# Attentions 0 to 2: two buffers for the split q and k, their transposes ahead of the output projection, and in attention 1 the copy of v on ACT

## The chip, the cores and the metric

The kernel runs on one core of a Trainium2 chip. The metric is the device time in microseconds (us) of one execution, as the median of several; lower is better. PE is TensorE, DVE VectorE, ACT ScalarE, POOL GpSimd and SP SyncE.

## What is computed

Four layers, each an attention and a feed-forward part, with residual sums, on 16 batch elements of 128 tokens by 128 channels. The change touches the three softmax attentions with 16 heads of 8 channels; the reference has them as the inner attention of the first feed-forward part, the cross attention of layer 1 and that of layer 2. The kernel calls them attentions 0, 1 and 2. In essence:

```python
# attention 0 (causal), 1 (keys from a context), 2 (context, with an additive mask)
h = layernorm(x)
q = (h @ wq).reshape(b, t, 16, 8);  k = (src @ wk).reshape(b, t, 16, 8);  v = (src @ wv).reshape(b, t, 16, 8)
scores = einsum('bqhd,bkhd->bhqk', q, k) / sqrt(8)        # masked
ctx = einsum('bhqk,bkhd->bqhd', softmax(scores), v).reshape(b, t, 128)
x = x + ctx @ wo + bo
```

Behind each of the three stands a routed mixture of experts, whose rows are scattered to memory and gathered back. A fourth attention with 64 channels a head and a dense feed-forward part end the kernel; the change does not touch them.

## The kernel before, in words

Each engine has its own program, written by hand, and they meet only at semaphores: `wait(engine, semaphore, count)` ahead of an instruction, `.then_inc(semaphore, 1)` behind one. An attention is a pipeline over the 16 batch elements. `pipeline` calls each engine's `body(s)` for steps s = -4 to 16; in a step s the engine works on several elements at once: `s` itself, `a = s+1`, `nx = s+2`, `n3 = s+3`, `st = s+4` and `pr = s-1`. So the order of the lines in `body` is the order of each engine's queue, and an engine whose next instruction waits holds back all that stands behind it.

The way of one element through the engines:

- DVE and ACT compute its layernorm (L528, L371, L373, L552; in attention 0 L545 and L549). PE transposes it (L179, `transpose_x`), ACT keeps the result (L388, `keep_xT`), PE projects it to q, k and v (L187, or L190 and L191, `project`), DVE takes them from PSUM into `K.qkv`, which has two buffers (L562 and L563, or L565 and L567, `keep_qkv`; semaphores `kv_done` and `q_done`).
- POOL splits k and then q into bf16 parts, so that bf16 products give close to f32 precision: `split_k` and `split_q` write `K.ks` and `K.qs`, four instructions each by the helper `split` and its `copy` (L699, 384 elements; L464; L699, 256 elements; L466), and in attentions 1 and 2 one more for the key mask (L707). There is one buffer of each, so `split_k(n3)` waits for `kt_ready` and `split_q(n3)` for `qt_ready` of the element before, that is, until PE has transposed it. Between the two POOL copies v of `nx` into `K.vaug` (`keep_v`, also L699, 128 elements), which waits until all products with v of the element two before are done (`pv_done`).
- PE transposes q and k, eight pieces each (L200 `transpose_q`, L208 `transpose_k`), ACT copies q's out of PSUM (L393), and ACT (attentions 1 and 2, L397) or DVE (attention 0, L572) copies k's.
- PE forms the scores in rows (L234, with masks L217 in attention 0) for their maximum, which DVE takes (L586; in attention 2 L580) and splits (L594 to L598, `split_max`, semaphore `m3_ready`). PE transposes the maximum (L243, `transpose_max`), ACT keeps it (L401). PE forms the scores in columns (L255, with masks L217 in attentions 0 and 2), subtracts the maximum (L264), ACT takes the exponentials (L407), PE multiplies with v (L276, `probs_v`).
- ACT copies the heads (L411), PE transposes them (L286), DVE divides by the sum (L606, L608), PE transposes again (L294), ACT keeps it (L415), PE multiplies by the output weights (L301, `out_project`), DVE adds the bias (L618, `residual`, semaphore `y_done`); `transpose_max` of the next step waits for `y_done`, since it writes the same bank. In attention 1 DVE adds the sum to x itself (L626), otherwise POOL does, behind `split_q` (L733, L734, L736).

In attention 1 POOL also starts two indirect DMAs a step that fetch rows of the expert part before (L492, `fetch_pair`), for elements 4 to 15 in its steps -4 to 7, behind `split_q`; DVE adds the rows four steps later (L500).

PE's queue in a step ends with these calls, so:

```python
# attn_pe
        if pr.exists():
            out_project(pr)
        ...
        if nx.exists():
            transpose_q(nx)
            transpose_k(nx)
        if s.exists():
            probs_v(s, 2)
            probs_v(s, 3)
```

## Time and profile before

| | |
|---|---|
| median of 3 runs | 1179.03 us (1175.23 to 1181.37) |
| the profiled execution: its time, its span | 1175.09 us, 1173.3 us |
| busy, share of the span | PE 78%, PE weight load 57%, DVE 64%, ACT 54%, POOL 56% |
| chain that ended last, by engine | PE 44%, DVE 15%, POOL 15%, issue 11%, ACT 9%, DMA 2% |
| attention 0, in the span | about 97 to 258 us |
| attention 1 | about 369 to 518 us |
| attention 2 | about 593 to 759 us |

The shares of busy time are averages over stages with different limits, so they do not tell what bounds one attention; that is read from a stretch of each. A profiled row gives an instruction's start in the span, its duration, the engine, the line, and in brackets how long its engine had been idle and who released it. Matmul ends are modelled, and a matmul row that covers several instructions gives the time from the first start to the last end.

### The profile page before, as it was taken

Reading aid. Unit: us, or ns where it says so; the run is one execution under the profiler, and the core shown is the slowest. Engines: PE = TensorE matmul, PEld = TensorE weight load, DVE = VectorE, ACT = ScalarE, POOL = GpSimd, SP = SyncE. Lnnn points to the kernel's source line nnn. Section 1 sums busy time; section 2 is a strip of 40 time slices with the busy share of each in tenths; the row PEclk is TensorE's granted clock in tenths of the full one; section 3 lists DMA queues with packets and bytes.
Section 4 is the critical chain, followed back from the end, with each engine's and each line's share of the span. In section 5 each row is a group of like instructions: output and inputs, shape, how many; then the busy total and the mean of one; then the engine's idle time right before and its main releaser. Section 6 shows DMA issues by size and latency. Waiting matters only on the chain.

```text
span 1173.3 us, 30812 instructions
## 1 busy us (share of the span) xinstructions
PE 913.1 (78%) x9301; PEld 669.2 (57%) x9301; DVE 747.5 (64%) x2735; ACT 630.9 (54%) x1915; POOL 662.8 (56%) x904
## 2 busy tenths in 40 slices
PE   2645999860993888866948999759578999999868
PEld 1522556540992555646826666559245666666657
DVE  5854877862343777853447677734568777777754
ACT  2742666530552677742425666424266878787753
POOL 3754576547666888645485667355564555455510
PEclk9986999975996799977958999869789999999989
DMA  3073000001226000002270000012100000000001
GB/s 116 18 307 132 3 0 0 1 26 49 73 83 217 26 26 23 4 26 62 63 289 13 8 9 3 18 51 67 45 21 6 10 9 4 9 9 8 1 2 36
DMA packets 50354, 54.90 MB, mean 47 GB/s; under 512 B 7248, under 2 KB 43600, under 8 KB 49232
## 3 DMA queue, kind: packets, MB, share of 16 engines
q1 hardware_dynamic: 39840, 29.01, 7.8%
q10 hardware_dynamic: 6320, 16.30, 3.7%
q0 software_dynamic: 4096, 8.40, 2.2%
q8 instruction: 48, 0.79, 0.3%
q14 instruction: 50, 0.41, 0.1%
HBM read 34.02 MB, written 19.66 MB: 46 GB/s over the span
## 4 chain that ended last, share of the span: by engine, by line
PE 44%; DVE 15%; POOL 15%; issue 11%; ACT 9%; DMA 2%; SPq 1%; ACTq 1%; POOLq 0%; DVEq 0%
PE bank L1483 7%; PE bank L1039 6%; PE bank L1049 5%; ACT shared L1613 4%; PE bank L217 3%; PE bank L1502 3%; POOL rows_in L1368 3%; DVE shared L580 3%; PE bank L276 2%; POOL qs L699 2%; POOL ks L699 2%; PE bank L1511 2%; POOL grouped L508 2%; PE bank L286 1%; DVE ss L1706 1%
## 5 line engine op out<-in xcount | busy, mean ns | idle before, releaser
L407 ACT ACTIVATE shared<-bank 128x512 f32<-128x512 f32 x192 | 104.2, 595 | 47.0 <-PE bank L264 45.0
L1381 POOL TENSOR_TENSOR shared<-early,one 128x512 f32<-128x512 f32 x85 | 88.2, 1040 | 68.5 <-PE bank L1039 68.5
L1797 POOL TENSOR_TENSOR shared<-shared,rec 128x512 f32<-128x512 f32 x64 | 78.7, 1246 | 74.5 <-DVE rec L1691 74.5
L1613 ACT ACTIVATE shared<-bank,m 128x128 f32<-128x128 f32 x256 | 90.8, 381 | 50.8 <-DVE m L1686 50.7
L586 DVE TENSOR_REDUCE m<-bank 128x4 f32<-128x512 f32 x128 | 82.0, 682 | 35.8 <-PE bank L234 35.4
L699 POOL TENSOR_TENSOR ks<-qkv,one 128x384 bf16<-128x384 f32 x96 | 69.5, 724 | 50.4 <-PE bank L208 31.4
L1791 POOL TENSOR_TENSOR early<-early 128x1024 f32<-128x1024 f32 x32 | 60.8, 1901 | 63.2 <-ACT early L1590 63.1
L580 DVE CUSTOM_DVE_ANT_0 shared<-bank,amf 128x128 bf16<-128x128 f32 x256 | 56.7, 286 | 30.4 <-issue 30.4
L699 POOL TENSOR_TENSOR qs<-qkv,one 128x384 bf16<-128x384 f32 x96 | 69.1, 720 | 3.8
L276 PE MATMUL bank<-shared,vaug 128*32 128x128 f32 x1536 | 63.5, 283 | 0.3 <-ACT shared L407 0.3
L1325 DVE TENSOR_SCALAR shared<-bank,b1s 128x128 f32<-128x128 f32 x92 | 28.0, 346 | 50.7 <-PE bank L1039 50.7
L393 ACT COPY shared<-bank 128x1024 bf16<-128x1024 bf16 x48 | 48.5, 1010 | 20.3 <-PE bank L200 20.2
L1613 ACT ACTIVATION_READ_ACCUMULATOR shared<-bank,m 128x1 f32 x256 | 56.3, 220 | 0.0
L1686 DVE TENSOR_REDUCE m<-bank 128x4 f32<-128x512 f32 x64 | 41.2, 685 | 20.4 <-PE bank L1502 20.2
L234 PE MATMUL bank<-shared 64*128 64x128 bf16 x768 | 40.2, 227 | 16.7 <-ACT shared L397 6.6
L1511 PE MATMUL bank<-consts,shared 128*128 128x128 f32 x256 | 38.8, 282 | 18.2 <-POOL shared L1797 18.2
L1696 DVE COPY w<-bank 128x512 f32<-128x512 f32 x64 | 42.9, 688 | 13.9 <-PE bank L1511 12.7
L1039 PE MATMUL bank<-early,shared 128*128 128x128 f32 x368 | 51.7, 286 | 0.0
L234 PEld LDWEIGHTS bank<-shared 64*128 64x128 bf16 x768 | 23.5, 97 | 46.8 <-issue 28.3
L179 PE MATMUL bank<-consts,xn 128*128 128x128 f32 x48 | 17.1, 357 | 42.5 <-DVE xn L549 16.1
L1049 PE MATMUL bank<-w,shared 128*128 x368 | 48.9, 276 | 0.2
L1368 POOL DMA_INDIRECT rows_in<-early,slot x32 | 31.2, 974 | 31.2 <-DVE slot L1271 22.7
(349 smaller groups left out, 2805.0 us busy)
## 6 DMA issues: line engine op xcount, KB each, us to landing
rows_in<-w SPq DMA_DIRECT2D x4, 2048.0 KB, 14.5
rows_in<-shared SPq DMA_DIRECT2D x85, 64.0 KB, 1.6
ctx<-in_ctxT SPq DMA_DIRECT2D x64, 64.0 KB, 1.8
early<-in_w ACTq DMA_DIRECT2D x2, 2048.0 KB
w<-in_w ACTq DMA_DIRECT2D x2, 2048.0 KB
early<-in_w ACTq DMA_DIRECT2D x3, 1024.0 KB, 17.9
early<-rows_in SPq DMA_DIRECT2D x46, 64.0 KB, 1.8
extra<-rows_in SPq DMA_DIRECT2D x39, 64.0 KB, 1.7
```

Source lines behind the costliest of these rows:

```text
L276: mm = nc.tensor.matmul(K.pO[32 * a:32 * a + 32, u * T:(u + 1) * T], K.vaug[:, s.par, unit_head(u, a), :], K.pt[:, u % 2, a * T:(a + 1) * ...
L407: nc.scalar.activation(K.pt[:, u % 2, :], K.pC[u % 2][:, :], ACT.Exp).then_inc(K.exp_done, 1)
L580: op = nc.vector.tensor_tensor_reduce(K.masked[:, u, a, :], K.pS[u % 2][:, a * T:(a + 1) * T], K.amf[:, 0, :], 1.0, 3.0 * NEG, ALU.add, AL ...
L586: nc.vector.reduce_max(unit_max(K, u), K.pS[u % 2][:, :].rearrange("p (a k) -> p a k", a=G), AX.X).then_inc(K.smax_done, 1)
L699: return nc.gpsimd.tensor_tensor(out, x, one.to_broadcast(list(x.shape)), ALU.mult)
L1039: mm = nc.tensor.matmul(hidden_bank(K, j, hb), K.w1t[:, j % 2, hb * T:(hb + 1) * T], F.xtT[:, j % 2, :], start=True, stop=True)
L1049: mm = nc.tensor.matmul(K.pY[j % 2][:, 0:D], K.th[:, j % 2, hb, :], one_of(F.w3, e, hb), start=(hb == 0), stop=(hb == F.blocks - 1))
L1368: nc.gpsimd.indirect_dma_start(K.rows_in, bass.IndirectOffsetOnAxis(ap=slot[:, b:b + 1].bitcast(U32), axis=0), K.ffn[kind].rx[:, b, :], No ...
L1381: nc.gpsimd.tensor_tensor(K.w1t[:, j % 2, :], F.w1[:, bass.ds(e, 1), :].rearrange("p a n -> p (a n)"), K.one[:, :].to_broadcast([D, 4 * T] ...
L1483: op = nc.tensor.matmul(free(f"{'QKV'[which]}{half}")[:, :], src, K.w3qkv[:, which, half * 512:(half + 1) * 512], start=True, stop=True)
L1613: op = nc.scalar.activation(K.pt[:, u % 2, a * T:(a + 1) * T], K.pS[u % 2][:, a * T:(a + 1) * T], ACT.Exp, bias=K.m[:, h:h + 1], accum_out ...
L1797: nc.gpsimd.tensor_tensor(p, p, K.rec[:, 4 * u:4 * u + 4].unsqueeze(2).to_broadcast([T, 4, T]), ALU.mult).then_inc(K.p3_ready.sem, 1)
```

## The change

`K.qs` and `K.ks` get a second buffer, chosen by the parity of the element. `split_k` and `split_q` then wait for the transposes of the element two before instead of one before. PE calls `transpose_q(nx)` and `transpose_k(nx)` ahead of `out_project(pr)`. In attention 1 `keep_v(nx)` leaves POOL's queue and stands in ACT's behind `keep_kT(nx)`, as a plain copy with the same waits. The set-up clears both buffers. Lines of the changed kernel below L347 are up to 9 higher than before.

```diff
@@ -197,7 +197,7 @@
         wait(pe, K.kv_done, k0 + (s + 2).within())
         wait(pe, K.q_done, k0 + (s + 2).within())
         for j in range(H // 2):
-            mm = nc.tensor.transpose(K.pPb[:, j * T:(j + 1) * T], K.qs[:, j * 128:(j + 1) * 128], K.identb[:, :])
+            mm = nc.tensor.transpose(K.pPb[:, j * T:(j + 1) * T], K.qs[:, s.par, j * 128:(j + 1) * 128], K.identb[:, :])
         mm.then_inc(K.qt_ready, 1)
 
     def transpose_k(s):
@@ -205,7 +205,7 @@
         wait(pe, K.xT_done, k0 + (s + 2).within())
         wait(pe, K.oT_done, k0 + (s + -2).within())
         for j in range(H // 2):
-            mm = nc.tensor.transpose(K.pTb[:, j * T:(j + 1) * T], K.ks[:, j * 128:(j + 1) * 128], K.identb[:, :])
+            mm = nc.tensor.transpose(K.pTb[:, j * T:(j + 1) * T], K.ks[:, s.par, j * 128:(j + 1) * 128], K.identb[:, :])
         mm.then_inc(K.kt_ready, 1)
 
     def mask(bank, causal):
@@ -344,15 +344,15 @@
         if s.exists():
             col_scores(s, 1)
             subtract_max(s, 1)
+        if nx.exists():
+            transpose_q(nx)
+            transpose_k(nx)
         if pr.exists():
             out_project(pr)
         if s.static() and s.c == B - 2:
             route_logits(nc, pe, K, lay, 1)
         if s.static() and s.c == B - 1:
             route_logits(nc, pe, K, lay, 2)
-        if nx.exists():
-            transpose_q(nx)
-            transpose_k(nx)
         if s.exists():
             probs_v(s, 2)
             probs_v(s, 3)
@@ -395,6 +395,13 @@
     def keep_kT(s):
         wait(act, K.kt_ready, s.n + k0 + 1)
         nc.scalar.copy(K.kt[:, s.par, :, :].rearrange("p j q -> p (j q)"), K.pTb[:, 0:8 * T]).then_inc(K.kt_done, 1)
+
+    def keep_v(s):
+        k = s.n + k0
+        wait(act, K.kv_done, k + 1)
+        wait(act, K.pv_done, 4 * (k - 1))
+        nc.scalar.copy(K.vaug[:, s.par, :, 0:HD],
+                       K.qkv[:, s.par, 2 * D:3 * D].rearrange("p (h d) -> p h d", h=H)).then_inc(K.v_done, 1)
 
     def keep_mT(s):
         wait(act, K.mT_ready, s.n + k0 + 1)
@@ -448,6 +455,8 @@
             keep_qT(nx)
         if lay and nx.exists():
             keep_kT(nx)
+        if lay == 1 and nx.exists():
+            keep_v(nx)
         if s.static() and s.c == B - 4:
             route_rstd(nc, act, K, lay, 0)
             route_rstd(nc, act, K, lay, 1)
@@ -701,12 +710,12 @@
     def split_k(s):
         k = s.n + k0
         wait(pool, K.kv_done, k + 1)
-        wait(pool, K.kt_ready, k)
+        wait(pool, K.kt_ready, k - 1)
         if lay:
 
-            nc.gpsimd.tensor_copy(K.ks[:, :].rearrange("p (h c) -> p h c", h=H)[:, :, 6 * HD],
+            nc.gpsimd.tensor_copy(K.ks[:, s.par, :].rearrange("p (h c) -> p h c", h=H)[:, :, 6 * HD],
                                   batch(K.pcol[lay], s.n).to_broadcast([T, H]))
-        kb = K.ks[:, :].rearrange("p (h b w d) -> p h b w d", h=H, b=4, w=2)
+        kb = K.ks[:, s.par, :].rearrange("p (h b w d) -> p h b w d", h=H, b=4, w=2)
         c = Chain(pool, K.ksplit_step, k, 3)
         split(c, nc.gpsimd, copy, K.ks_ready, K.qkv[:, s.par, D:2 * D], kb[:, :, 0:3, 0, :], kb[:, :, 0:2, 1, :],
               kb[:, :, 2, 1, :])
@@ -714,8 +723,8 @@
     def split_q(s):
         k = s.n + k0
         wait(pool, K.q_done, k + 1)
-        wait(pool, K.qt_ready, k)
-        q = K.qs[:, :].rearrange("p (h b d) -> p h b d", h=H, b=8)
+        wait(pool, K.qt_ready, k - 1)
+        q = K.qs[:, s.par, :].rearrange("p (h b d) -> p h b d", h=H, b=8)
         c = Chain(pool, K.qsplit_step, k, 3)
         split(c, nc.gpsimd, copy, K.qs_ready, K.qkv[:, s.par, 0:D], q[:, :, 3:6, :], q[:, :, 0:2, :], q[:, :, 2, :])
 
@@ -739,7 +748,7 @@
         nx, n3, pr = s + 2, s + 3, s + -1
         if n3.exists():
             split_k(n3)
-        if nx.exists():
+        if lay != 1 and nx.exists():
             keep_v(nx)
         if n3.exists():
             split_q(n3)
@@ -2003,8 +2012,8 @@
     nc.vector.memset(K.linv[:, :, :], 1.0)
     nc.vector.memset(K.m3[:, :], 0.0)
     nc.vector.memset(K.oneh[:, :, :], 0.0)
-    nc.vector.memset(K.ks[:, :], 0.0)
-    nc.vector.memset(K.qs[:, :], 0.0).then_inc(K.set_step, 1)
+    nc.vector.memset(K.ks[:, :, :], 0.0)
+    nc.vector.memset(K.qs[:, :, :], 0.0).then_inc(K.set_step, 1)
     dve.wait_ge(K.consts_loaded, 16)
     nc.vector.tensor_copy(K.identb[:, :], const("ident"))
     nc.vector.tensor_copy(K.identr[:, :], const("ident"))
@@ -2026,7 +2035,7 @@
     nc.vector.tensor_scalar(K.pcol[1][:, :, 0], K.mcol[:, 0, :], 1.0, -NEG, ALU.subtract, ALU.mult)
     nc.vector.tensor_scalar(K.pcol[2][:, :, 0], K.mcol[:, 1, :], NEG, 2.0, ALU.mult, ALU.mult)
     dve.wait_ge(K.set_step, 1)
-    nc.vector.memset(K.qs[:, :].rearrange("p (h c) -> p h c", h=H)[:, :, 6 * HD], 1.0)
+    nc.vector.memset(K.qs[:, :, :].rearrange("p n (h c) -> p (n h) c", h=H)[:, :, 6 * HD], 1.0)
 
     z, t = K.row("scale0"), K.sp
     c = Chain(dve, K.sp_step, 0, 11)
@@ -2169,7 +2178,7 @@
 
         K.ctx, K.ctx_v, K.xT = sb("ctx", [D, 2, T]), sb("ctx_v", [D, 2, T]), sb("xT", [D, 2, T])
         K.xn, K.qkv = sb("xn", [T, D]), sb("qkv", [T, 2, 3 * D])
-        K.qs, K.ks = sb("qs", [T, H * 64], BF16), sb("ks", [T, H * 64], BF16)
+        K.qs, K.ks = sb("qs", [T, 2, H * 64], BF16), sb("ks", [T, 2, H * 64], BF16)
         K.qt = shared[:, 0:1024].bitcast(BF16).rearrange("p (c j q) -> p c j q", c=2, j=8)
         K.kt = shared[:, 1024:2048].bitcast(BF16).rearrange("p (c j q) -> p c j q", c=2, j=8)
         K.heads, K.vaug, K.pt = sb("heads", [128, 4 * T]), sb("vaug", [T, 2, H, 32]), shared[:, 2048:3072].rearrange("p (c n) -> p c n", c=2)
```

PE, one step in the middle of attention 1. L264 subtracts the maximum of scores, L301 is the output projection, L200 and L208 are the transposes of q and k, L276 the products with v, L243 the transpose of the maximum in the next step. Before:

```order
L294 MATMUL bank<-consts,on 128x128
L255 MATMUL bank<-shared 128x128 x8
L264 MATMUL bank<-mT,sel 128x128 x8
L301 MATMUL bank<-attn_w,oT 128x128
L87 REGISTER_ALU
L200 MATMUL bank<-identb,qs 128x128 x8
L208 MATMUL bank<-identb,ks 128x128 x8
L87 REGISTER_ALU
L276 MATMUL bank<-shared,vaug 32x128 x4
L87 REGISTER_ALU
L276 MATMUL bank<-shared,vaug 32x128 x4
```

With the change:

```order
L294 MATMUL bank<-consts,on 128x128
L255 MATMUL bank<-shared 128x128 x8
L264 MATMUL bank<-mT,sel 128x128 x8
L87 REGISTER_ALU
L200 MATMUL bank<-identb,qs 128x128 x8
L208 MATMUL bank<-identb,ks 128x128 x8
L301 MATMUL bank<-attn_w,oT 128x128
L87 REGISTER_ALU
L276 MATMUL bank<-shared,vaug 32x128 x4
L87 REGISTER_ALU
L276 MATMUL bank<-shared,vaug 32x128 x4
```

The output projection moved behind the sixteen transposes; nothing else on PE moved, in any of the three attentions.

POOL, one step in the middle of attention 1, from the split of k on. Before:

```order
L464 TENSOR_TENSOR qkv<-qkv,qs 128x128 [waits qsplit_step]
L699 TENSOR_TENSOR qs<-qkv,one 128x16x16 [waits qsplit_step]
L466 TENSOR_TENSOR qs<-qkv,qs 128x16x8 [waits qsplit_step]
L492 DMA grouped<-rows_in,slot 128x128 [waits y_taken]
L492 DMA extra<-rows_in,extra 128x128
L707 CAST ks<-pcol 128x16 [waits kt_ready,kv_done]
L699 TENSOR_TENSOR ks<-qkv,one 128x16x3x8
L464 TENSOR_TENSOR qkv<-qkv,ks 128x128 [waits ksplit_step]
L699 TENSOR_TENSOR ks<-qkv,one 128x16x2x8 [waits ksplit_step]
L466 TENSOR_TENSOR ks<-qkv,ks 128x16x8 [waits ksplit_step]
L699 TENSOR_TENSOR vaug<-qkv,one 128x16x8 [waits pv_done,kv_done]
L699 TENSOR_TENSOR qs<-qkv,one 128x16x24 [waits qt_ready,q_done]
```

With the change (L699 is now L708, L464 L473, L466 L475, L492 L501, L707 L716):

```order
L708 TENSOR_TENSOR qs<-qkv,one 128x16x16 [waits qsplit_step]
L475 TENSOR_TENSOR qs<-qkv,qs 128x16x8 [waits qsplit_step]
L501 DMA grouped<-rows_in,slot 128x128 [waits y_taken]
L501 DMA extra<-rows_in,extra 128x128
L716 CAST ks<-pcol 128x16 [waits kt_ready,kv_done]
L708 TENSOR_TENSOR ks<-qkv,one 128x16x3x8
L473 TENSOR_TENSOR qkv<-qkv,ks 128x128 [waits ksplit_step]
L708 TENSOR_TENSOR ks<-qkv,one 128x16x2x8 [waits ksplit_step]
L475 TENSOR_TENSOR ks<-qkv,ks 128x16x8 [waits ksplit_step]
L708 TENSOR_TENSOR qs<-qkv,one 128x16x24 [waits qt_ready,q_done]
L473 TENSOR_TENSOR qkv<-qkv,qs 128x128 [waits qsplit_step]
L708 TENSOR_TENSOR qs<-qkv,one 128x16x16 [waits qsplit_step]
```

The copy of v is gone from between the two splits. In attentions 0 and 2 it stays there, with its wait for `pv_done`.

ACT, the end of one step and the start of the next in attention 1 (L407 exponential, L393 and L397 copies of q and k, L401 of the maximum, L411 of the heads, L388 of x). Before:

```order
L407 ACTIVATE shared<-bank 128x512 [waits pv_done]
L87 REGISTER_ALU [waits c_ready]
L407 ACTIVATE shared<-bank 128x512 [waits pv_done]
L393 COPY shared<-bank 128x1024 [waits qt_ready]
L397 COPY shared<-bank 128x1024 [waits kt_ready]
L140 REGISTER_ALU
L140 COMPARE_AND_BRANCH
L401 COPY mT<-bank 128x128 [waits mT_ready]
```

With the change (L401 is now L408, L407 L414, L411 L418):

```order
L414 ACTIVATE shared<-bank 128x512 [waits pv_done]
L87 REGISTER_ALU [waits c_ready]
L414 ACTIVATE shared<-bank 128x512 [waits pv_done]
L393 COPY shared<-bank 128x1024 [waits qt_ready]
L397 COPY shared<-bank 128x1024 [waits kt_ready]
L87 REGISTER_ALU [waits kv_done]
L403 COPY vaug<-qkv 128x16x8 [waits pv_done]
L140 REGISTER_ALU
L140 COMPARE_AND_BRANCH
L408 COPY mT<-bank 128x128 [waits mT_ready]
```

The copy of v stands between that of k and that of the maximum.

## Rows read from the trace of the kernel before

**Rows 1.** Windows of attentions 1, 1, 0, 2: busy PE, PEld, DVE, ACT, POOL; clock.
```profile
396.37:461.00 64.63, 53.29 (x898) 37.26 (x897) 50.96 (x162) 48.16 (x100) 57.21 (x99) 1.00 0.09 27
461.00:490.00 29.00, 25.54 (x436) 18.37 (x436) 24.78 (x80) 21.97 (x47) 21.51 (x43) 1.00 0.03 8
129.00:220.00 91.00, 90.64 (x1291) 54.74 (x1294) 71.53 (x232) 58.68 (x144) 63.44 (x121) 1.00 0.00 1
640.00:725.00 85.00, 83.99 (x1170) 59.16 (x1169) 59.80 (x484) 56.41 (x118) 53.77 (x108) 0.98 0.02 7
```

**Rows 2.** The chain of waits, 425 to 450 us: shares by line, then pieces.
```profile
by line: POOL qs L699 19.5%; POOL ks L699 16.1%; issue 13.3%; POOL qkv L464 12.3%; POOL grouped L492 12.0%; POOL extra L492 11.3%; POOL qs L466 5.1%; POOL vaug L699 4.8%; POOL ks L707 3.2%; POOL ks L466 2.1%; POOLq L87 0.4%
...
429.09 0.27 POOL ks L707
...
431.74 0.40 POOL vaug L699
...
437.03 0.27 POOL ks L707
```

**Rows 3.** Timeline of PE in one step of attention 1: start, duration, [idle, releaser].
```profile
434.68 0.62 PE L200 MATMUL bank<-identb,qs 128*128 128x128 bf16 x8 [0.75 <-POOL qs L466]
...
437.50 0.40 PE L234 MATMUL bank<-shared 64*128 64x128 bf16 x8 [0.54 <-ACT shared L397]
```

**Rows 4.** Timeline, attention 1 after its last fetch.
```profile
474.63 0.26 POOL L707 CAST ks<-pcol 128x16 bf16<-128x16 f32 x1 [1.38 <-PE bank L208]
...
474.96 0.85 DVE L552 TENSOR_SCALAR xn<-x,mv,rs 128x128 f32<-128x128 f32 x1
...
475.17 1.05 ACT L397 COPY shared<-bank 128x1024 bf16<-128x1024 bf16 x1
...
476.46 0.40 PE L234 MATMUL bank<-shared 64*128 64x128 bf16 x8 [0.90 <-ACT shared L397]
...
477.15 0.27 ACT L388 COPY xT<-bank 128x128 f32<-128x128 f32 x1 [0.28 <-PE bank L179]
```

**Rows 5.** Timeline, one step of attention 0.
```profile
161.42 0.49 PE L301 MATMUL bank<-attn_w,oT 128*128 128x128 f32 x2
...
161.74 0.61 PE L200 MATMUL bank<-identb,qs 128*128 128x128 bf16 x8
...
162.11 0.29 DVE L618 TENSOR_TENSOR yb<-bank,rows 128x128 f32<-128x128 f32 x1
...
162.96 0.83 POOL L699 TENSOR_TENSOR ks<-qkv,one 128x384 bf16<-128x384 f32 x1 [1.74 <-PE bank L208]
...
163.42 0.23 PE L243 MATMUL bank<-identb,m 128*128 128x128 bf16 x1
...
164.40 0.60 PE L217 MATMUL bank<-causalb,identb 128*128 128x512 bf16 x2
```

**Rows 6.** Timeline, one step of attention 2.
```profile
691.79 0.41 DVE L565 TENSOR_TENSOR qkv<-bank,rows 128x256 f32<-128x256 f32 x1
...
693.67 0.49 PE L301 MATMUL bank<-attn_w,oT 128*128 128x128 f32 x2
...
694.89 0.28 DVE L618 TENSOR_TENSOR yb<-bank,rows 128x128 f32<-128x128 f32 x1
...
695.22 0.32 POOL L707 CAST ks<-pcol 128x16 bf16 x1 [2.53 <-PE bank L208]
...
695.56 0.23 PE L243 MATMUL bank<-identb,m 128*128 128x128 bf16 x1
```

**Rows 7.** Timeline, start of attention 0: DVE beside POOL.
```profile
112.34 0.83 POOL L699 TENSOR_TENSOR ks<-qkv,one 128x384 bf16<-128x384 f32 x1 [2.31 <-PE bank L208]
...
112.53 0.68 DVE L595 SCALAR_TENSOR_TENSOR mr<-m 128x16 f32<-128x16 f32 x1
```

**Rows 8.** DVE L595 by source line: duration ns min/median/max.
```profile
L595 DVE SCALAR_TENSOR_TENSOR mr<-m x48: 174/176/681, 112.5 to 743.9; 128x16 f32<-128x16 f32 x48
```

**Rows 9.** Timeline, set-up: DVE's wait for the constants.
```profile
7.37 0.23 DVE L2009 CAST identb<-consts 128x128 bf16<-128x128 f32 x1 [4.12 <-DMA consts<-in_consts]
```

## The prediction

> **What bounds the kernel now.** The shares of busy time on the profile's page say little, since four attentions and three expert parts follow one another; I read a window of each of the three attentions that the change touches, then who ends the waits in each.
>
> In attention 1, from 396.37 to 461 us, POOL is busy for 57.21 of 64.63 us and PE for 53.29 [rows 1]. The chain of waits from 425 to 450 us holds nothing but POOL and short issue gaps, no other engine; one round of it, from one key mask (L707) to the next, takes 437.03 - 429.09 = 7.94 us, and 0.40 of it is the copy of v [rows 2]. PE stands 0.75 us a step at the transpose of q (L200) until POOL has split it [rows 3]. So here POOL's own work is the limit: two splits, a copy of v and two indirect DMAs. After the last fetch this ends: POOL waits 1.38 us for PE's transpose of k (L208), and PE waits 0.90 us at the row scores (L234) for ACT's copy of k [rows 4].
>
> In attention 0 PE is busy for 90.64 of 91 us, in attention 2 for 83.99 of 85, at a granted clock of 1.00 and 0.98, which is 2.4 GHz all but throughout [rows 1]. POOL does wait for PE there, 1.74 us [rows 5] and 2.53 us [rows 6] a step, and those are the waits that the second buffers take away. But PE, the full engine, does not wait for POOL. A wait of an engine that nobody waits for is worth nothing.
>
> **The change, part by part.** The sum is made against the profiled execution, 1175.09 us.
>
> *Copy of v off POOL (attention 1).* POOL's chain runs unbroken from the split of element 0 to that of element 11, behind which it waits again. The copies of v of elements 0 to 10 stand in it, 11 of them: 11 x 0.40 = **-4.4 us** [rows 2]. It cannot give more there, since POOL's other work stays, and gives that much only if PE can go at 7.94 - 0.40 = 7.54 us a step; its wait of 0.75 us [rows 3] says that it can.
>
> *The same copy on ACT.* It is a 128x128 copy. The nearest row on ACT, the same size out of PSUM, takes 0.27 us [rows 4]; the other bound is POOL's 0.40 [rows 2]. I take 0.3. It stands behind the copy of k, so the row scores that wait for k are not touched; what is queued behind it is the copy of the maximum, that of the heads and that of x. PE needs the maximum only behind the eight matmuls of L234, 0.40 us [rows 4], and a transpose of x, and these wait for the copy of k just ahead; so 0.3 us late is about in time: 0 us, and if that cover is gone 0.3 a step over some 13 steps, 4 us in all. The Trainium skill, page "VectorE: DVE Perf Modes", section on the TRN2 errata, gives a ScalarE copy of 128 elements out of SBUF 350 cycles where the specification says 149, from which an estimate of 0.29 us follows; no row before shows such a copy, and by it the term would stay 0.
>
> *Second buffers.* Worth 0 by themselves: in attention 1's bound part POOL never reaches L707 before the transpose is done (no idle time ahead of it in the chain [rows 2]), elsewhere nobody waits for it. The two larger clears at the start, each another half microsecond, lie in the 4.12 us that DVE waits for its constants [rows 9]: 0.
>
> *What the second buffers trigger.* Now POOL starts its split as soon as DVE has q, k and v out of PSUM. In attention 2 that is 691.79 + 0.41 = 692.20 instead of 695.22 [rows 6], so the split of k falls on DVE's split of the maximum and its residual. The trace shows what that does. At 112.34 POOL ran 0.83 us, to 113.17; DVE's L595, begun at 112.53, ended at 113.21, in 0.68 us [rows 7] where its median is 0.176 [rows 8]. L552 took 0.85 us at 474.96 for the same reason [rows 4]. So a DVE instruction that works in SBUF waits until POOL's running one has ended.
>
> *Output projection behind the transposes.* No work is added on PE. L200 starts 0.32 us behind L301 now [rows 5, 6]; the sixteen transposes, put ahead, each eight 0.61 us long with some 0.14 of the last's end hidden by what follows, make the pair 0.94 us long and L301 that much later. DVE's residual L618 waits for it, and the next step's L243 waits for L618, since both use one PSUM bank. Attention 0: L301 would end near 162.90, L618 would run 162.95 to 163.24, and L243 starts at 163.42 anyway [rows 5]: 0.1 us to spare. Behind L618 stands DVE's copy of k, which would end near 163.9; PE asks for it at 164.40 [rows 5]. Attention 2: L301 to 695.15, L618 to 695.48, L243 at 695.56 [rows 6]: 0.03 us to spare, and POOL's split can hold up the DVE instructions ahead of L618. Bounds: no less than 0 a step, as PE has no idle time to win, and no more than about 0.35, which is L618 behind three held-up instructions. For attention 2 I take 0.1 a step over 11 steps, **+1.1 us**, nearer to the low bound since L618 itself reads PSUM and is not held up; for attention 0 I take 0, bounds 0 and 0.3.
>
> *Attention 1, the same two effects.* PE has 0.75 us to spare a step, so a later L618 costs nothing. But L618, L552 and the sums L500 now come about 1.1 us later and fall on POOL's L707, which ends only behind such a DVE instruction (0.32 us in [rows 6], 0.27 in [rows 2]): 9 steps x 0.06 = **+0.5 us** on the chain. In the four steps after the last fetch POOL's split lies on DVE's chain, and L552 or L500 held up as in [rows 4] (0.85 for 0.34) can delay the row maximum: bounds 0 and 0.5 a step, I take 0.25: **+1.0 us**.
>
> Fill and drain: 0. POOL is not what is waited for at the start of attentions 0 and 2, and where no `nx` exists the order is unchanged.
>
> **Sum:** -4.4 + 1.1 + 0.5 + 1.0 = **-1.8 us**, so 1173.3 us for an execution such as the profiled one. That one lies 3.9 us under the median of the three runs, 1179.03; the mean of all four is 1177.7. I carry the difference to that mean: 1177.7 - 1.8 = **1175.9 us**.
>
> **Rivals.** *Slower by collisions.* The place is the DVE queue between the split of the maximum and L618. If every held-up instruction reaches PE, attention 2 pays 0.35 x 11 = 3.9, attention 0 0.3 x 11 = 3.3, the steps after the last fetch 4 x 0.5 = 2.0, and with -4.4 + 0.5 the sum is +5.3; a little more (0.4 a step in attention 0, whose queue has two more such instructions) makes +6.4: 1184.1 us. It decides once L618 ends more than 0.1 us later than worked out. For it speaks the spare time of 0.03 us; against it, that L618 reads PSUM and that POOL pauses behind the split of k, waiting to copy v. The Trainium skill, page "SBUF — State Buffer", section "Who interferes with whom", says that VectorE and GpSimd share a port pair as an exclusive lock, for VectorE instructions with two SBUF inputs or in a 2-port mode, and that the one that starts first blocks the other wholly. By that rule the trace agrees (0.68 for 0.18), and it speaks against having POOL run ahead into DVE's work.
>
> *More is won.* If the hand-over between PE and POOL, not POOL's work, sets attention 1's pace, the earlier transposes also win PE's wait: 9 x 0.75 = 6.8 us [rows 3], 1170.9 us. Against it speaks that the chain shows no wait of POOL for PE.
>
> *Nothing.* The copy on ACT makes PE late by what POOL saves: 1177.7 us. It needs ACT to be the limit at 7.54 us a step, and ACT is busy 48.16 of 64.63 us [rows 1], 5.9 us a step, 6.2 with v. Attention 1's free steps, though, are bound by ACT's copies [rows 4].
>
> **How the numbers follow.** Forecast 0.58, collisions 0.14, more 0.13, nothing 0.15. Low end: the lowest base shown, 1175.1, less 5.5 (the full 4.4, a microsecond of unseen gain): 1169.6. High end: the median, 1179.0, and +2.5, where the collisions of attention 2 alone outweigh the gain: 1181.5; only the full collisions lie beyond. What measurement can tell from no change is 0.5%, 5.9 us. Forecast and nothing lie within it; faster takes the rival above and some of the forecast's spread, 0.19; slower takes the collisions and a little, 0.15; 0.66 is left.
>
> **What would show it.** Right: in attention 1 the chain between fetches is still POOL alone, with a round of 7.5 to 7.6 us, and PE still waits at L200; ACT's copy of v takes 0.3 us; POOL's waits for L208 are gone in attentions 0 and 2, whose steps keep their length within 0.1 us. Collisions: L595, L596 or L598 take 0.3 us or more there and L243 waits for L618. Wrong: a round of 7.1 us or less in attention 1, or a wait for ACT's copy of the maximum.

## The result, and the profile after

The changed kernel takes 1186.05 us (median of 8 runs, 1181.39 to 1189.34), the kernel before 1178.37 us on the same chip (8 runs, 1175.1 to 1184.57). The ratio is 1.0059, with an interval of 1.0032 to 1.0085: slower, by a little over half a percent, where 1175.9 us and no measurable change was forecast. The profiled execution took 1188.95 us, its span is 1187.1 us. Two single executions that were disturbed, one of e11 (1214.70 us) and one of e12 (4561.19 us), are left out of the medians below.

Below line 347 of the changed kernel the code lies up to 9 lines lower: L699, L707, L595, L618, L552 and L464 are now L708, L716, L604, L627, L561 and L473. PE's lines are unchanged. "After" below is the changed kernel.

Four windows of the kernel after answer to [rows 1]: attention 1 between fetches, behind them, attention 0, attention 2. Columns: window, its length, busy us of PE, PEld, DVE, ACT, POOL with the instructions, granted clock, DMA share, GB/s.

```profile
404.00:469.00 65.00, 54.68 (x921) 38.07 (x919) 61.17 (x165) 50.39 (x112) 57.17 (x93) 1.00 0.10 27
469.00:500.00 31.00, 24.95 (x432) 17.62 (x431) 29.70 (x92) 23.21 (x53) 21.84 (x42) 1.00 0.02 5
131.00:222.00 91.00, 90.22 (x1280) 53.88 (x1278) 78.63 (x231) 59.09 (x143) 65.65 (x123) 1.00 0.00 1
654.00:739.00 85.00, 82.79 (x1188) 58.19 (x1186) 65.46 (x499) 56.33 (x118) 56.61 (x113) 1.00 0.02 7
```

The steady parts of attentions 0 and 2 are nearly as before: PE is busy for 90.22 of 91 us in attention 0 (90.64 before), and for 82.79 of 85 in attention 2 (83.99). DVE is what changed: 78.63 us against 71.53 in attention 0, for the same work.

The chain of waits of the kernel after, 433 to 458 us, answers to [rows 2]: shares by line, then pieces (start, duration).

```profile
by line: POOL qs L708 19.3%; POOL ks L708 16.1%; POOL grouped L501 16.0%; issue 12.3%; POOL qkv L473 12.1%; POOL extra L501 11.3%; POOL qs L475 6.8%; POOL ks L475 5.1%; POOL ks L716 3.2%; POOLq L87 0.5%
...
436.00 0.27 POOL ks L716
436.27 0.73 POOL ks L708
437.00 0.07 issue
437.07 0.57 POOL qkv L473
...
443.71 0.27 POOL ks L716
```

POOL alone, still, and without the copy of v: a round of 443.71 - 436.00 = 7.71 us where it was 7.94.

So the steady steps lose nothing that explains 8 us. Most of the loss is at the **ends**, as the attentions drain and the routing of the expert layer comes in. I measure an attention from the first to the last copy of its projected heads on ACT (the tile oT, one a step). That copy by source line, three windows, of the kernel before and then of the kernel after (duration ns, first and last start in us):

```profile
L415 ACT COPY oT<-bank x16: 265/265/266, 127.9 to 253.9; 128x128 f32<-128x128 f32 x16
L415 ACT COPY oT<-bank x16: 265/265/265, 401.9 to 516.9; 128x128 f32<-128x128 f32 x16
L415 ACT COPY oT<-bank x16: 265/265/267, 628.3 to 757.6; 128x128 f32<-128x128 f32 x16
```
```profile
L422 ACT COPY oT<-bank x16: 266/266/267, 129.9 to 262.8; 128x128 f32<-128x128 f32 x16
L422 ACT COPY oT<-bank x16: 266/266/267, 409.6 to 529.8; 128x128 f32<-128x128 f32 x16
L422 ACT COPY oT<-bank x16: 266/266/267, 642.5 to 771.1; 128x128 f32<-128x128 f32 x16
```

Attention 0 goes from 126.0 to 132.9 us, attention 1 from 115.0 to 120.2, attention 2 from 129.3 to 128.6. Between these copies the first eleven steps sum to 89.8 and 90.4 us in attention 0, to 85.1 and 84.1 in attention 1; the last four to 36.2 and 42.5 in attention 0, to 29.9 and 36.1 in attention 1. That is 6.3 and 6.2 us in eight steps, in which not one instruction was added. Their windows in the kernel after (the last four steps of attentions 0 and 1, in part):

```profile
229.00:238.00 9.00, 7.08 (x94) 4.00 (x94) 6.86 (x26) 2.48 (x5) 1.26 (x3) 0.88 0.01 2
238.00:255.00 17.00, 16.48 (x123) 11.14 (x123) 8.10 (x29) 6.96 (x16) 0.94 (x2) 0.50 0.01 2
...
511.00:525.00 14.00, 14.00 (x127) 10.41 (x125) 6.08 (x23) 5.54 (x12) 0.00 (x0) 0.51 0.01 1
```

For 17 us in attention 0, and for 14 in attention 1, the granted clock is 0.50, the lower of TensorE's two levels, 1.2 GHz. PE is then full with a third fewer matmuls (123 in 17 us; the kernel before ran 170 in the 16 us from 238 to 254, at 1.00).

### The profile page after: what moved, and what is told of

It is laid out like the page before. It is cut to its first block, busy times and chain, and to the rows that moved or that the text cites. A ratio compares the mean times of both kernels' runs of the same rounds, so it can differ in the third digit from the quotient of the medians.

```text
span 1187.1 us, 30805 instructions
## 1 busy us (share of the span) xinstructions
PE 925.5 (78%) x9301; PEld 675.9 (57%) x9301; DVE 776.2 (65%) x2735; ACT 634.8 (53%) x1931; POOL 660.3 (56%) x888
## 4 chain that ended last, share of the span: by engine, by line
PE 45%; DVE 17%; POOL 13%; issue 10%; ACT 9%; DMA 3%; SPq 1%; ACTq 1%; POOLq 0%; DVEq 0%
PE bank L1492 7%; PE bank L1048 6%; PE bank L1058 5%; ACT shared L1622 4%; PE bank L217 3%; PE bank L1511 3%; POOL rows_in L1377 3%; DVE shared L589 2%; PE bank L276 2%; PE bank L1520 2%; POOL qs L708 2%; POOL ks L708 1%; PE bank L286 1%; DVE ss L1715 1%; PE bank L187 1%
## 5 line engine op out<-in xcount | busy, mean ns | idle before, releaser
L414 ACT ACTIVATE shared<-bank 128x512 f32<-128x512 f32 x192 | 104.3, 595 | 49.5 <-PE bank L264 46.8
L595 DVE TENSOR_REDUCE m<-bank 128x4 f32<-128x512 f32 x128 | 82.1, 683 | 17.4 <-PE bank L234 16.9
L708 POOL TENSOR_TENSOR ks<-qkv,one 128x384 bf16<-128x384 f32 x96 | 69.3, 721 | 33.6 <-DVE qkv L571 29.7
L708 POOL TENSOR_TENSOR qs<-qkv,one 128x384 bf16<-128x384 f32 x96 | 70.0, 729 | 3.8
L276 PE MATMUL bank<-shared,vaug 128*32 128x128 f32 x1536 | 65.6, 291 | 0.3 <-ACT shared L414 0.3
L393 ACT COPY shared<-bank 128x1024 bf16<-128x1024 bf16 x48 | 48.5, 1011 | 14.4 <-PE bank L200 14.4
L1520 PE MATMUL bank<-consts,shared 128*128 128x128 f32 x256 | 39.2, 284 | 18.3 <-POOL shared L1806 18.3
```

Of the source, the lines that this page charges most:

```text
L276: mm = nc.tensor.matmul(K.pO[32 * a:32 * a + 32, u * T:(u + 1) * T], K.vaug[:, s.par, unit_head(u, a), :], K.pt[:, u % 2, a * T:(a + 1) * ...
L414: nc.scalar.activation(K.pt[:, u % 2, :], K.pC[u % 2][:, :], ACT.Exp).then_inc(K.exp_done, 1)
L595: nc.vector.reduce_max(unit_max(K, u), K.pS[u % 2][:, :].rearrange("p (a k) -> p a k", a=G), AX.X).then_inc(K.smax_done, 1)
L708: return nc.gpsimd.tensor_tensor(out, x, one.to_broadcast(list(x.shape)), ALU.mult)
```

## The experiments

The first question was which part does it. **Theory A**: the second buffers let POOL run into DVE's work. **Theory B**: the output projection behind the transposes makes the ends late. Four kernels, each with part of the change:

**e1: second buffers alone.**
```diff
-        wait(pool, K.kt_ready, k)
+        wait(pool, K.kt_ready, k - 1)
-        wait(pool, K.qt_ready, k)
+        wait(pool, K.qt_ready, k - 1)
```
(and `s.par` in the indices of qs and ks, as in the change)

> Only the second buffers of the split q and k: POOL may run ahead in all three attentions, PE's order and the copy of v are as before. Theory A (the loss comes from POOL running ahead into DVE's work, which makes PE idle longer where the attentions drain, so that its clock falls to 1.2 GHz there for longer): slower by 4 to 10 us, the drain steps of attention 0 or 1 longer than the 13.2 and 10.4 us of before, more time at a granted clock of 0.5. Theory B (the loss comes from the output projection behind the transposes): within 2 us of before, drains as before.

Measured: 1181.59 us (12 runs, 1176.64 to 1191.57), ratio 1.0025, interval 0.9993 to 1.0058. That is +3.0 us, between the two forecasts, and the interval (-0.8 to +6.8 us) excludes neither. The profile shows the sign of theory A in attention 1: its last four steps take 35.0 us, not 29.9, with 13.6 us at a clock of 0.50. So this run leaves theory A open; a cost of the buffers of some 3 us is likely and not shown.

**e2: PE's order alone**, single buffers.
```diff
+        if nx.exists():
+            transpose_q(nx)
+            transpose_k(nx)
         if pr.exists():
             out_project(pr)
...
-        if nx.exists():
-            transpose_q(nx)
-            transpose_k(nx)
```

> Only the transposes ahead of the output projection, with one buffer each and v on POOL. Theory A: within 2 us of before. Theory B: slower by 4 to 10 us with the clock low in the drains. In both the steady steps of attention 0 and 2 stay within 0.1 us.

Measured: 1190.55 us (10 runs), ratio 1.0088, interval 1.006 to 1.0116. Theory B, and more than it asked for: this part alone costs 11.9 us, more than the whole change, which has the gain of v (next) against it.

**e3: ACT's copy of v alone**, in attention 1.
```diff
+        if lay == 1 and nx.exists():
+            keep_v(nx)
...
-        if nx.exists():
+        if lay != 1 and nx.exists():
             keep_v(nx)
```

> Only the copy of v on ACT in attention 1. Both theories: attention 1's bound steps fall from 7.93 to about 7.55 us, as POOL's other work meets DVE's where it did before; 3 to 5 us faster in all, unless attention 1's drain shows the lower clock, which would speak for a third cause, chance of where the low stretches fall.

Measured: 1174.14 us (12 runs), ratio 0.9961, interval 0.9932 to 0.999: 4.5 us less than the 1178.63 of the kernel before beside it (interval 1.2 to 8.0 us), where the term was 4.4. Its chain of waits, 425 to 450 us:

```profile
by line: DVE m L595 34.7%; DVE x L509 17.8%; DVE xn L561 9.4%; issue 8.0%; DVE qkv L574 6.6%; DVE rec L615 4.0%; DVE m L605 3.3%; DVE bn L537 3.2%; DVE qkv L576 3.2%; DVE yb L627 2.5%; DVE m L603 2.3%; DVE m L607 2.3%; DVE mr L604 2.2%; DVE
...
429.60 0.34 DVE xn L561
429.94 1.42 DVE x L509
...
431.87 1.29 DVE m L595 x2
```

The chain is DVE's now, where POOL's was before: one 0.40 us copy was all that POOL could give up before DVE became the limit.

**e4: all three parts, in attention 1 only.**
```diff
-        if nx.exists():
+        if lay == 1 and nx.exists():
             transpose_q(nx)
             transpose_k(nx)
...
+        if lay != 1 and nx.exists():
+            transpose_q(nx)
+            transpose_k(nx)
...
-        wait(pool, K.kt_ready, k - 1)
+        wait(pool, K.kt_ready, k - (lay == 1))
```
(and the same for `qt_ready`)

> All three edits, but in attention 1 alone; attentions 0 and 2 wait and are ordered as before. Theory A: attention 0 is as before (drain step 13.2 us), so about half of the loss is gone; attention 1 still has 7.70 us steps and a long drain: 0 to 4 us slower than before. Theory B: the same, since the order is moved in attention 1 too; this run shows how much attention 0 alone costs.

Measured: 1181.97 us (12 runs), ratio 1.0014, interval 0.9992 to 1.0036. Some 3 to 4 us of the loss are gone with attentions 0 and 2, and the gain of v is spent in attention 1 itself, whose last four steps take 36.9 us in the profile.

Now the order: where does it cost? All four kernels of the next group ran beside a kernel before of 1178.89 us.

**e5: the change with the old order.** The transposes go back behind `out_project`; buffers and v stay.

> The change with PE's old order: two buffers each and ACT's copy of v in attention 1 stay, the transposes of split q and k go back behind the output projection. The parts seen alone gave -4.5 us (v) and +3 us (buffers, unclear). Theory C (the order is what costs): 1176 to 1179 us, 6 to 10 us below the changed kernel, and the 14 us stretches at half clock at the ends of attentions 0 and 1 mostly gone. Theory D (any of the three parts disturbs the ends of the attentions alike): 1183 to 1187 us, as the changed kernel.

Measured: 1177.97 us (12 runs), ratio 1.0003, interval 0.9977 to 1.0029. Theory C: the order is what costs. The gain of v is not seen either: these are -0.9 us where v alone gave -4.5, so the buffers again seem to cost 3 to 4 us, but no run shows it clear of noise.

**e6: the new order in all steps but the last two that have transposes.** The condition stands ahead of the moved transposes, its opposite at the old place.
```diff
-        if nx.exists():
+        if not (s.static() and s.c >= B - 4) and nx.exists():
             transpose_q(nx)
             transpose_k(nx)
         if pr.exists():
             out_project(pr)
...
+        if (s.static() and s.c >= B - 4) and nx.exists():
+            transpose_q(nx)
+            transpose_k(nx)
```

> The changed kernel with PE's new order in the filling and steady steps alone; in the last two steps that still have transposes (batches 14 and 15) they stand behind the output projection as before. Theory C1 (the loss arises where the steady steps pass into the routing, because the output projection is late there): 1177 to 1180 us. Theory C2 (the loss is collected in the steady steps: 0.15 us a step in attention 0, 0.1 in attention 2, and PE a little less busy): 1183 to 1187 us, as the changed kernel.

Measured: 1176.09 us (12 runs, 1173.43 to 1177.95), ratio 0.9979, interval 0.9962 to 0.9996. Theory C1, and a shade under its bound.

**e7: the opposite**, the new order in those two steps alone.

> The opposite: PE's old order in the filling and steady steps, the new order only in the last two steps with transposes. Theory C1: 1183 to 1187 us, as the changed kernel, with the steps of attention 0 before the end at 8.1 us. Theory C2: 1176 to 1180 us.

Measured: 1190.36 us (6 runs), ratio 1.0107, interval 1.0086 to 1.0129. Worse than forecast by C1: two steps of each attention hold the whole loss, 12.4 us against e5. The profiled execution is the fastest of the six (1184.86 us), and in it the last four steps are 4.7 us longer than in e5 in attention 1, 1.4 us in attention 2 and 0.3 us in attention 0. Why e7 is slower than the changed kernel itself (1184.98 us beside it), from which it differs by the old order in the earlier steps, stays open (the two intervals just overlap), like the 1.9 us between e5 and e6, which differ in all steps.

**e8: the changed kernel again.**

> The changed kernel as it is, for a second profiled execution and more times beside the other three. If the falls of TensorE's granted clock at the ends of attentions 0 and 1 (17 and 14 us at 1.2 GHz) belong to the change, they stand in this profile too, within 2 us of the same places, and the last three steps of attention 0 take 32 us again. If they are one draw of many, the low stretches lie elsewhere here, and the mean granted clock of the runs is nearer to that of the kernel before (0.89 in both); the median stays at 1183 to 1188 us.

Measured: 1184.98 us (8 runs), ratio 1.0066, interval 1.004 to 1.0091. Its profile, of the slowest of the 8 executions (1195.85 us), answers both ways. In attention 1 the fall is there again: from 508 to 521 us the clock is 0.61. In attention 0 it lasts only 3 us or so this time, and the attention takes 257.9 - 129.8 = 128.1 us, not 132.9:

```profile
L422 ACT COPY oT<-bank x16: 266/266/267, 129.8 to 257.9; 128x128 f32<-128x128 f32 x16
...
L422 ACT COPY oT<-bank x16: 266/266/267, 642.2 to 778.9; 128x128 f32<-128x128 f32 x16
```

The second line is attention 2, and here the long fall has moved to it: from 757 to 770 us the clock is 0.50, the last four steps take 39.2 us where the first profile had 33.3, and the attention 136.7 us instead of 128.6. So the long falls belong to the ends, but in which attentions they come differs from one execution to the next. Both profiles of the changed kernel took longer than its medians: their clocks over the span, 0.885 and 0.884, lie under the mean of either set of 8 runs (0.889 and 0.890), and the 0.897 of the profiled run of the kernel before lies above the mean of the 93 later executions of that kernel, 0.891.

What happens in those two steps? Timeline of e6 (old order there), attention 1, the step of batch 13 into that of 14:

```profile
499.23 0.71 PE L301 MATMUL bank<-attn_w,oT 128*128 128x128 f32 x2
...
500.30 0.29 DVE L638 TENSOR_TENSOR x<-x,yb 128x128 f32<-128x128 f32 x1
...
500.51 2.13 DVE L1188 TENSOR_SCALAR early<-x,rmv,rrs 128x128 f32<-128x128 f32 x8
...
502.78 0.66 PE L995 MATMUL bank<-consts,early 128*128 128x128 f32 x4
...
503.76 1.25 DVE L598 TENSOR_REDUCE m<-bank 128x4 f32<-128x512 f32 x2
...
504.62 0.40 PE L264 MATMUL bank<-mT,sel 64*128 64x128 bf16 x8 [1.18 <-ACT mT L411]
```

The same rows of e7 (new order there):

```profile
500.90 0.29 DVE L638 TENSOR_TENSOR x<-x,yb 128x128 f32<-128x128 f32 x1
...
501.11 2.14 DVE L1188 TENSOR_SCALAR early<-x,rmv,rrs 128x128 f32<-128x128 f32 x8
...
502.48 0.63 PE L995 MATMUL bank<-consts,early 128*128 128x128 f32 x4 [0.59 <-DVE early L1188]
...
504.36 1.25 DVE L598 TENSOR_REDUCE m<-bank 128x4 f32<-128x512 f32 x2
...
505.22 0.40 PE L264 MATMUL bank<-mT,sel 64*128 64x128 bf16 x8 [2.11 <-ACT mT L411]
```

With the output projection late, DVE's residual (L638) comes 0.60 us later, and so does all that is queued behind it on DVE: the eight scalings for the routing (L1188), its statistics, the row maxima (L598). The two traces are not in step, though: ACT's copy oT ahead of these rows stands at 498.37 us in e6 and at 497.51 in e7, so behind that copy the residual is 1.46 us later. Not all of it is the order, since the clock is low in part of both traces here, and e7 runs its transposes at 1.03 and 1.06 us for eight (0.61 in e6). At full clock, e9 against e12 below, L264 comes 0.43 us later behind the copy in attention 1. ACT's copy of the maxima waits behind the statistics' own two small activations, so PE waits for it at L264: 2.11 us instead of 1.18. The windows then, e7 first (up to about the end of the wait, and behind it), e6 second:

```profile
496.00:505.00 9.00, 6.52 (x90) 4.87 (x88) 6.47 (x28) 3.86 (x9) 0.00 (x0) 0.77 0.01 3
507.00:517.00 10.00, 10.00 (x91) 7.64 (x89) 4.89 (x19) 3.17 (x8) 0.00 (x0) 0.50 0.01 2
```
```profile
496.00:505.00 9.00, 7.27 (x108) 5.03 (x106) 7.47 (x29) 5.32 (x13) 0.00 (x0) 0.81 0.01 3
506.00:516.00 10.00, 9.71 (x148) 7.58 (x145) 7.02 (x28) 6.30 (x15) 0.81 (x1) 1.00 0.01 2
```

PE was busy for 6.52 of 9 us in e7, 7.27 in e6; behind that the clock is 0.50 for ten microseconds in e7, and 1.00 in e6. From L264 (505.22, 504.62) to the next step's L243 (514.73, 510.67) the same matmuls in the same order take 9.51 and 6.05 us.

Is that so in every profile? The ends of all profiles without added work, each with its three attentions 0 / 1 / 2 (the wait is the second of the two at L264, and the stretches were read in windows of 0.1 us):

| kernel | order in the last two steps | wait at L264, us | longest stretch at 0.50, us | last four steps, us |
|---|---|---|---|---|
| before | old | 2.23 / 1.12 / 0.84 | 3.3 / 3.3 / 1.0 | 36.2 / 29.9 / 32.1 |
| e3 | old | 2.23 / 1.06 / 0.84 | none / 3.3 / none | 34.8 / 28.9 / 31.9 |
| e1 | old | 2.23 / 1.30 / 0.85 | 3.3 / 13.6 / none | 36.6 / 35.0 / 32.0 |
| e5 | old | 2.23 / 0.97 / 0.85 | 3.3 / 6.7 / none | 36.3 / 31.4 / 32.0 |
| e6 | old | 2.23 / 1.18 / 0.85 | 3.3 / 3.4 / none | 36.6 / 29.9 / 32.0 |
| e4 | old / new / old | 2.23 / 2.12 / 0.85 | 3.3 / 13.6 / 0.7 | 36.7 / 36.9 / 32.1 |
| e2 | new | 2.23 / 2.12 / 1.79 | 16.9 / 10.1 / 0.5 | 42.6 / 35.1 / 33.3 |
| e7 | new | 2.23 / 2.11 / 1.79 | 3.3 / 10.2 / 0.9 | 36.6 / 36.1 / 33.3 |
| after | new | 2.22 / 2.11 / 1.79 | 16.9 / 13.6 / 0.5 | 42.5 / 36.1 / 33.3 |
| after (e8) | new | 2.23 / 2.11 / 1.79 | 3.3 / 10.2 / 13.6 | 37.7 / 36.1 / 39.2 |

In attention 1 the new order doubles this wait, and all five profiles with it have a stretch of 10 us or more at half clock; of the five with the old order one has, e1. In attention 2 the wait doubles too, and one profile of four has the long stretch. In attention 0 the wait is 2.2 us in either order, and only two of the four profiles with the new order have it, none with the old: how the order brings it about there is not shown. The first of the two waits in attention 1, 1.2 us before, is 1.8 us in e1 and 2.2 us in e5 and e6, so the second buffers lengthen a wait as well.

Does the clock cause the delay, or only go with it? **C3**: the idle time lets the clock fall, and the fall is the loss. **C4**: the steps are longer by their waits, the clock accompanies it. The test is to put work that nobody reads into that wait: no wait is shortened by it. Four kernels got it, beside a kernel before of 1179.39 us.
```diff
+        if s.static() and B - 3 <= s.c <= B - 2:
+            for _ in range(10):
+                nc.tensor.matmul(K.pT[:, 2 * T:4 * T], K.identb[:, :],
+                                 K.qt[:, s.par, 0:2, :].rearrange("p j q -> p (j q)"),
+                                 start=True, stop=True, skip_group_check=True)
         if s.exists():
             subtract_max(s, 0)
```

**e9: added to the changed kernel.**

> The changed kernel, and in the two steps in which the statistics of the routing hold the maxima back (batches 13 and 14 of each attention) ten more matmuls of 256 columns that nobody reads, put where TensorE waits for the transposed maxima: some 1.1 us of work at 2.4 GHz inside a wait of about 2.1 us in attention 1. Theory C3 (moved ahead there, the transposes make the residual late and so the statistics and the maxima, which lengthens that wait from 1.2 to 2.1 us, and the idle time lets the granted clock fall to 1.2 GHz for the steps behind it): the clock stays at 2.4 GHz through most of the ends, 1178 to 1182 us, some 5 us below the changed kernel. Theory C4 (the steps behind the last transposes are longer by their waits, and the clock only accompanies it): 1185 to 1190 us, no better or worse by the added work.

Measured: 1178.46 us (12 runs, 1173.63 to 1180.97), ratio 0.9991, interval 0.9969 to 1.0014. Theory C3. PE in the same wait of attention 1, then windows of both ends (attention 0, twice; attention 1, twice):

```profile
501.67 1.26 PE L322 MATMUL bank<-shared,identb 128*128 128x256 bf16 x10
503.75 0.40 PE L264 MATMUL bank<-mT,sel 64*128 64x128 bf16 x8 [0.83 <-ACT mT L412]
```
```profile
227.00:236.00 9.00, 8.60 (x118) 5.52 (x118) 6.94 (x26) 3.33 (x6) 1.32 (x4) 1.00 0.01 2
236.00:252.00 16.00, 13.29 (x187) 9.32 (x187) 11.53 (x48) 9.29 (x21) 2.37 (x4) 1.00 0.01 3
495.00:505.00 10.00, 8.29 (x136) 6.05 (x138) 7.84 (x31) 6.77 (x15) 0.00 (x0) 1.00 0.02 4
505.00:516.00 11.00, 10.48 (x167) 8.00 (x161) 7.81 (x32) 6.60 (x16) 1.38 (x2) 1.00 0.01 4
```

PE still waits for the same copy, but the clock is 1.00 throughout (its mean over the runs is 0.896, after 0.889), and attentions 0 and 1 are shorter by 7.2 and 7.1 us than in the first profile after (125.7 and 113.1 us from first to last copy). The added work and the wait left behind it, 501.67 to 503.75, are together as long as the wait was, so what went is the idleness and not the wait. Attention 2 is 2.1 us longer (130.7 us), in its first two steps.

**e10, e11: added to the kernel before, and to e3.**

> The kernel before with the same added matmuls. Its wait there is about 1.2 us, so that the ten fill it to the brim. Theory C3: it has less to win, since its clock falls for 3.4 us at a time there: 1175 to 1179 us. Theory C4: 1179 to 1182 us, the added work shows.

> The kernel before with ACT's copy of v in attention 1 alone (1174 us), and the added matmuls. Theory C3: 1170 to 1175 us. Theory C4: 1174 to 1178 us.

Measured: 1173.74 us (12 runs), ratio 0.9953, interval 0.9927 to 0.9979; and 1172.41 us (11 runs), ratio 0.9947, interval 0.9923 to 0.9972. The kernel before, too, pays for this wait: e10 wins 5.6 us, 1.3 us more than C3 gave it at most. To e3 the added work gives nothing that can be told from noise (0.9961 without it). e11 is the fastest kernel of the study, though it can't be told from e10 or e3.

**e12: added to e6.**

> The changed kernel with the old order in the last two steps that have transposes (1176 us), and the added matmuls. Theory C3: 1171 to 1176 us, with less low clock at the ends of the attentions. Theory C4: 1176 to 1179 us.

Measured: 1177.70 us (11 runs), ratio 0.9984, interval 0.9961 to 1.0008. A miss of C3: e6 gains nothing. In the profiles the three ends are 2.3 us shorter than in e6, and the first two steps of attention 2 are 2.5 us longer (11.56 and 10.17 us for 10.88 and 8.40), in a stretch whose clock is 0.82 and was 1.00 (631 to 650 us): another place where the clock falls in one execution and not in the next. What the run is good for is the pair with e9: they differ by the order in the last two steps alone, and that is 0.8 us with the added work. Without it, the same edit is 9.4 us (1185.5, the mean of the two medians of after, against e6) or 12.4 (e7 against e5).

## Why the prediction was wrong

**The step that failed** is "Fill and drain: 0", with its reason, "where no `nx` exists the order is unchanged". The order is indeed unchanged there, but the last two steps with an `nx` already carry the routing's work on DVE, and the output projection's lateness was costed against the wrong neighbour: against L243's spare time in a steady step, not against what stands behind the residual on DVE's queue at the end. There it reaches PE, in a wait that grows from some 1.2 to 2.1 us in attention 1 and from 0.85 to 1.8 in attention 2. At full clock that is cheap: 0.8 us in e9 against e12, no more than the runs can tell from nothing (1.9 us in the ends of their profiles). With the clock's falls it is 9 to 12 us. That the falls follow from PE's idleness is shown by e9 and e10; for attention 0, where the wait at L264 did not grow, the way from the order to the fall stays open.

**The term "Second buffers: 0"** may have failed as well: e1 measured +3.0 us, and e5 lacks the gain of v by 3.6, neither clear of noise. The three parts alone add up to -4.5 + 3.0 + 11.9 = +10.4 us, more than the +7.7 and +6.1 us of the two measurements of the whole.

**The copy of v, -4.4.** Right in size: -4.5 alone (e3); that they agree to 0.1 us is luck, with an interval of 1.2 to 8.0 us. The forecast that the chain stays POOL's with a round of 7.5 to 7.6 us did not hold: in e3 a step takes 7.58 us, but the chain is DVE's; in the changed kernel it is POOL's at 7.71. The copy on ACT takes 0.32 us where I took 0.3, and the estimate from the Trainium skill, page "VectorE: DVE Perf Modes", section on the TRN2 errata, gave 0.29; here the measurement is the higher by a tenth. L403 of the kernel after:

```profile
L403 ACT COPY vaug<-qkv x16: 311/324/332, 390.6 to 506.7; 128x128 f32<-128x128 f32 x16
```

**POOL's chain beside DVE's work, +0.5.** Right in kind, at another instruction, and too small. The key mask's row, which the term named, is 0.27 us as before (L716 above); L473 behind the first split takes 0.56 us in the median where it was 0.43 (the piece at 437.07 above), 0.13 x 9 = 1.2 us. It goes with the order: in e5, with both buffers and the old order, it takes 0.43 us. The steps behind the last fetch: 7.67, 7.57 and 7.21 us against 7.24, 7.22 and 7.07 in e3, +0.9 where +1.0 was taken; e5 has them too (7.67, 7.56, 7.20), so these are the buffers'. By rows, then, v and its two debts give -4.4 + 1.2 + 0.9 = -2.3 where I had -2.9.

**The steady steps of attentions 0 and 2.** Forecast 0 and +1.1. Attention 0 measured +0.6 over eleven steps; the second buffers do that, not the order, since e1 shows the same step of 8.22 us in place of 8.08. In attention 2, two steps take 8.53 + 8.38 us after and 8.55 + 8.27 before, which makes +0.5 over eleven. The spare times of 0.1 and 0.03 us on which these two terms rest do not follow from their rows, which give 163.42 - 163.24 = 0.18 and 695.56 - 695.48 = 0.08 us. POOL's waits for L208 went as forecast, but only to be replaced; POOL's waits in attention 0 of the kernel after (total us, times, longest):

```profile
POOL vaug L708 <- PE bank L276: 12.0, 11, 1.2
POOL ks L708 <- DVE qkv L571: 5.9, 10, 0.8
```

The rival **"slower by collisions"** named 1184.1 us, near the result, for a reason that is not the one: the nearness is chance. The held-up instructions exist: L604, [rows 8] before, in attention 0 after:

```profile
L604 DVE SCALAR_TENSOR_TENSOR mr<-m x12: 174/489/578, 130.7 to 221.3; 128x16 f32<-128x16 f32 x12
```

A median of 0.489 us for 0.176. Such instructions explain most of DVE's 7 us more of busy time, and the shared port pair of the Trainium skill ("SBUF — State Buffer", section "Who interferes with whom") fits them. Its other sign is there too: L243 waits for L627, up to ten times in attention 2 (2.6 us in all, at its weight load). But the steady steps grow by no more than the +0.6 and +0.5 above. And e1, whose instructions are held up as much (0.492 us), costs 3 us (unclear), while e2, which has the old single buffers, costs the most. The rivals "more is won" and "nothing" are excluded by the measured loss.

**What stays open.** Why the long fall comes in attention 0 in one profile of the changed kernel and in attention 2 in the other, why e1 has one with the old order, why e7 is slower than the changed kernel, and whether the added work does more for e12 than its times show. The idle time ahead of the falls is shown to matter; how much of it the chip bears, no run here measured. The executions of one kernel differ by up to 16 us (1173.03 to 1189.04 us in 35 runs of the kernel before), and their profiles by where the clock falls.

## What to carry to other kernels

Cost an order change in every kind of step that the pipeline has, the last ones above all: there other work joins the queues, and an instruction that is half a microsecond late delays all that is queued behind it. Where TensorE waits for a microsecond or two between short steps, read the granted clock of the stretch behind the wait before calling the wait small; a handful of matmuls that nobody reads, put into the wait, is a cheap test. Here it was also a cure for the changed kernel and the kernel before, though it gave e3 and e6 nothing that could be told from noise. And take more than one profile before explaining a few microseconds.

## What the runs showed that I had not expected

- A wait of PE that grew from 1.18 to 2.11 us stood ahead of ten microseconds at 1.2 GHz, and matmuls that nobody reads, 1.26 us of them in this wait, took such stretches away, and 7 us off the median (1178.46 in e9, 1185.5 as the mean of the two medians of the kernel after). The Trainium skill, page "TensorE: Matmul & The Clock Gate", Part 1, says that a gate sets the clock to one of two levels by how busy PE has been; the trace agrees, and shows that no long pause is needed for it to fall.
- The gain of one small copy, 0.40 us a round on POOL, was about all that was to be had there: in e3 the next limit, DVE's chain, lay directly behind, at 7.58 us a step.
- DVE's L561 in attention 1, a tensor_scalar of 128x128, took 1.42 us in the median beside POOL's splits where L552 took 0.34 before, and cost next to nothing, since PE's transpose of x waited 0.3 us a step for it at most, in steps that POOL sets. It is the new order that brings it there: in e5 the median is 0.343 us. By source line, attention 1 of the kernel after:

```profile
L561 DVE TENSOR_SCALAR xn<-x,mv,rs x12: 341/1420/1433, 404.1 to 490.0; 128x128 f32<-128x128 f32 x12
```
